# Shared-expert products move from GpSimd to VectorE, TensorE's expert loop is reordered, and attention's score products are 128 columns wide

## The diff under test

- The twelve multiplications of the shared expert are issued by VectorE: blocks 0 to 3 ahead of the first turn, blocks 4 and 5 in turns 1 and 2. GpSimd keeps the gathers and two clears.
- TensorE does shared block 3 where block 4 was, and blocks 4 and 5 inside turns 0 and 1; their PSUM banks change. Inside a turn the order becomes up, next transpose, (shared block), down of the turn before, transpose of silu, and then the shared down products and one-hot products, a turn earlier than before.
- The four 32-column products of `smax` and of `scores` become one of 128 columns. In `project` only the form of the statement differs.
- The third query projection (`rope_mm`) comes after the second `smax`; VectorE does its steps after the first `maxparts`, and SyncE sends the first max row before a stack of queries and before `qout(2)`.

```diff
--- before.py
+++ after.py
@@ -310,6 +310,8 @@
         EARLY = LEAD - RISE // 2
         NMAX = B * NH // 2
         QBANK = (6, 4, 0)
+        SHB = (4, 2, 4, 2, 2, 2)
+        SHFREE = (0, 0, 1, 2, 4, 5)
         NJ = 16
 
         def experts(k):
@@ -428,10 +430,10 @@
             for b in (2, 3):
                 ones(b)
                 stack(b, "k")
+            sp.wait_ge(qp_out[1], 32)
+            maxrow(0)
+            stack(2, "q")
             qout(2)
-            sp.wait_ge(qp_out[1], 32)
-            stack(2, "q")
-            maxrow(0)
             stack(3, "q")
             for b in range(B):
                 if b + 1 < B:
@@ -558,14 +560,6 @@
             pool.iota(IOTT, [[1, T]], base=1, channel_multiplier=0,
                       allow_small_or_imprecise_dtypes=True).then_inc(const_ok, 1)
 
-            def shared(u):
-                n2, f = divmod(u, 3)
-                m = SHF[f][1]
-                dst = SA[0:m, f, n2 * 512:n2 * 512 + 512]
-                pool.wait_ge(sh_th, u + 1)
-                done(pool.tensor_tensor(SGT[0:m, u, :], SGT[0:m, u, :], ths(u)[0:m, :], ALU.mult))
-                pool.tensor_tensor(dst, dst, SGT[0:m, u, :], ALU.mult).then_inc(sh_act, 1)
-
             pool.wait_ge(ix_ok, 1)
             pool.wait_ge(rows_out, 16)
             pool.wait_ge(wts_out, 16)
@@ -582,10 +576,6 @@
                     pool.memset(XBZ, 0.0).then_inc(pad_ok, 1)
                     pool.wait_ge(oh_ok, B)
                     pool.memset(ATZ, 0.0).then_inc(pad_ok, 1)
-                if k == 3:
-                    for u in range(6):
-                        shared(u)
-
             def padded(b):
 
                 if b >= 2:
@@ -694,7 +684,7 @@
                     act.wait_ge(rows_out, 16)
                 n2, f = divmod(u, 3)
                 m = SHF[f][1]
-                b0 = 4 - 2 * (u % 2)
+                b0 = SHB[u]
                 act.activation(ths(u)[0:m, :], PS[0:m, b0, :], ACT.Tanh, scale=0.5).then_inc(act_step, 1)
                 act.activation(SGT[0:m, u, :], PS[0:m, b0, :], ACT.Copy, scale=0.5)
                 act.activation(SA[0:m, f, n2 * 512:n2 * 512 + 512], PS[0:m, b0 + 1, :], ACT.Copy).then_inc(sh_bank, 1)
@@ -704,7 +694,7 @@
             shared(0)
             act.wait_ge(ss_ok, 1)
             act.activation(EX, SS, ACT.Exp).then_inc(ex_ok, 1)
-            for u in range(1, 5):
+            for u in range(1, 4):
                 shared(u)
 
             def xbcopy(k):
@@ -745,14 +735,13 @@
                 ins.then_inc(at_ok, 1)
 
             xbcopy(0)
-            shared(5)
             for k in range(KT0):
                 gate(k)
-                if k >= 1:
-                    atcopy(k - 1)
                 if k + 1 < KT0:
                     xbcopy(k + 1)
-            atcopy(KT0 - 1)
+                if k < 2:
+                    shared(4 + k)
+                atcopy(k)
             for c in range(QC - 1):
                 for s in range(2):
                     cast(QR["parts"], QR["a"], c, s, True)
@@ -955,10 +944,10 @@
                 n2, f = divmod(u, 3)
                 f0, m = SHF[f]
                 if u >= 2:
-                    pe.wait_ge(sh_bank, u - 1)
+                    pe.wait_ge(sh_bank, SHFREE[u])
                 for half in range(2):
                     for k in range(LB):
-                        last = pe.matmul(PS[0:m, 4 - 2 * (u % 2) + half, :],
+                        last = pe.matmul(PS[0:m, SHB[u] + half, :],
                                          SHW[:, k, half * SH + f0:half * SH + f0 + m],
                                          XNT[:, k, n2 * 512:n2 * 512 + 512], start=(k == 0), stop=(k == 1))
                 last.then_inc(sh_pe, 1)
@@ -975,7 +964,6 @@
                                  stop=True, skip_group_check=True)
             last.then_inc(pos_pe, 1)
             shared(2)
-            shared(3)
 
             pe.wait_ge(const_ok, 8)
             for b in range(B):
@@ -993,7 +981,7 @@
             for i in range(4):
                 last = pe.transpose(PS[:, 1, 96 * i:96 * i + 96], IXS[:, i * P:i * P + P], IDF[0:96, 0:96])
             last.then_inc(ixt_pe, 1)
-            shared(4)
+            shared(3)
 
             def xb_turn(k):
                 pe.wait_ge(xg_in[k % 4], 16 * (k // 4 + 1))
@@ -1009,7 +997,7 @@
                 if k >= 1:
                     pe.wait_ge(as_ok, k)
                 else:
-                    pe.wait_ge(sh_bank, 5)
+                    pe.wait_ge(sh_bank, 3)
                 def product(e, j, lhsT, first, final):
                     jj = e % 4
                     return pe.matmul(PS[32 * jj:32 * jj + 32, 4, 0:2 * INTER], lhsT[:, 32 * jj:32 * jj + 32],
@@ -1081,27 +1069,30 @@
                               stop=True, skip_group_check=True)
 
             xb_turn(0)
-            shared(5)
             for k in range(KT0):
                 up(k)
                 if k + 1 < KT0:
                     xb_turn(k + 1)
-                if k == 5:
+                if k < 2:
+                    shared(4 + k)
+                if k >= 1:
+                    down(k - 1)
+                at_turn(k)
+                if k == 4:
                     pe.wait_ge(sh_act, 6)
                     pe.wait_ge(sh_bank, 6)
                     pe.wait_ge(ix_ok, 1)
                     for b in range(4):
                         sharedown(b)
-                if k == 7:
+                if k == 6:
                     for b in range(4, 8):
                         sharedown(b)
-                if k in (6, 8):
-                    first_pair(range(3) if k == 6 else range(3, 7))
-                if k >= 9:
+                if k == 5:
+                    first_pair(range(3))
+                if k == 7:
+                    first_pair(range(3, 6))
+                if k >= 8:
                     first_pair([k - 2])
-                at_turn(k)
-                if k >= 1:
-                    down(k - 1)
             first_pair([KT0 - 2])
             down(KT0 - 1)
             def smax(M):
@@ -1117,11 +1108,9 @@
                     pe.wait_ge(s_max, M - 1)
                 for hh in range(2):
                     for m in range(LB):
-                        for j in range(4):
-                            q0 = m * P + 32 * j
-                            last = pe.matmul(PS[32 * j:32 * j + 32, 4 - 2 * (M % 2) + hh, m * L:m * L + L],
-                                             QST[b % NPLACE][0:NT, 2 * g + hh, q0:q0 + 32],
-                                             KST[b % NPLACE][0:NT, 2 * g + hh, :], start=True, stop=True)
+                        last = pe.matmul(PS[:, 4 - 2 * (M % 2) + hh, m * L:m * L + L],
+                                         QST[b % NPLACE][0:NT, 2 * g + hh, m * P:m * P + P],
+                                         KST[b % NPLACE][0:NT, 2 * g + hh, :], start=True, stop=True)
                 last.then_inc(s_pe, 1)
 
             def maxturn(b):
@@ -1144,10 +1133,14 @@
                     last = combine(k, b)
                 if b % 2 == 1:
                     last.then_inc(mo_pe, 1)
+                if b in (3, 5):
                     pe.wait_ge(ln_ok, LN3 + b // 2)
                     rope_mm(b // 2 - 1, 2, XN, qp_pe, None, QBANK[b // 2 - 1])
             while early:
                 smax(early.pop(0))
+                if early and early[0] == 2:
+                    pe.wait_ge(ln_ok, LN3 + QC - 1)
+                    rope_mm(QC - 2, 2, XN, qp_pe, None, QBANK[QC - 2])
                 if early and early[0] == UN + 1:
                     maxturn(0)
 
@@ -1163,11 +1156,8 @@
                 if H >= 2:
                     pe.wait_ge(p_ok, H - 1)
                 for m in range(LB):
-                    for j in range(4):
-                        k0 = m * P + 32 * j
-                        last = pe.matmul(PS[32 * j:32 * j + 32, H % 2, m * L:m * L + L],
-                                         KST[b % NPLACE][0:SROWS, h, k0:k0 + 32], QST[b % NPLACE][0:SROWS, h, :],
-                                         start=True, stop=True)
+                    last = pe.matmul(PS[:, H % 2, m * L:m * L + L], KST[b % NPLACE][0:SROWS, h, m * P:m * P + P],
+                                     QST[b % NPLACE][0:SROWS, h, :], start=True, stop=True)
                 last.then_inc(st_pe, 1)
 
             def values(Q, m):
@@ -1210,7 +1200,8 @@
 
             def project(b):
                 pe.wait_ge(ot_ok, b + 1)
-                pe.matmul(PS[:, 7, 256:512], WT[:, 3, :], OT, start=True, stop=True).then_inc(wm_pe, 1)
+                last = pe.matmul(PS[:, 7, 256:512], WT[:, 3, :], OT, start=True, stop=True)
+                last.then_inc(wm_pe, 1)
 
             def xturn(b):
 
@@ -1538,6 +1529,16 @@
             for k in range(2):
                 onehot(k)
 
+            def shared(u):
+                n2, f = divmod(u, 3)
+                m = SHF[f][1]
+                dst = SA[0:m, f, n2 * 512:n2 * 512 + 512]
+                dve.wait_ge(sh_th, u + 1)
```

(14 more changed lines are left out.)

## The program it belongs to

```python
# block 0, ffn: h = layernorm(x), 1024 tokens x 256
probs = softmax(masked(h @ gate_w.T)); topk_w, topk_idx = top_k(probs, 6)   # 32 experts, 48 slots each
xb = rows gathered by expert and slot                                       # (32, 48, 256)
g, u = split(einsum('ech,ehf->ecf', xb, w_gate_up))                         # 2 x 176 columns
yb = einsum('eci,eih->ech', silu(g) * u, w_down)
out = weighted sum of each token's 6 rows of yb
gs, us = split(h @ ws_gate_up)                                              # shared expert, 2 x 352
out = out + silu(gs) * us @ ws_down
# block 1, attention, per sequence b and head h
q, k = rope(Wq @ layernorm(x) + bq), rope(Wk @ ctx + bk)                    # 8 channels per head, 256 positions
prob = softmax(q.T @ k / sqrt(8)); x = x + tanh(g) * (Wm @ (prob @ v) + bm)
```

## Baseline

| what | value |
|---|---|
| time, median of 3 runs (lowest to highest) | 482.08 us (481.59 to 488.37) |
| profiled execution: time / span | 482.14 us / 480.4 us |
| TensorE matmul busy | 400.6 us (83%) x4199 |
| VectorE / ScalarE / GpSimd busy | 283.3 (59%) / 147.9 (31%) / 122.5 us (26%) |
| chain that ended last | PE 68%, DVE 13%, DMA 6%, POOL 5%, issue 3%, ACT 2% |
| 140 to 160 us: PE, DVE, POOL busy; granted clock | 13.93, 10.32, 16.11 us; 0.99 |
| 160 to 180 us: the same | 11.35, 7.51, 6.83 us; 0.59 |
| 260 to 280 us: the same | 9.98, 15.78, 0.00 us; 0.63 |
| 320 to 340 us: the same | 19.96, 17.94, 2.77 us; 1.00 |

### One profiled run, no edit

How to read it: one execution, slowest core, us unless ns; L and a number is a source line. 1 busy time by engine, 2 the same in 40 slices (tenths; PEclk the granted TensorE clock), 3 DMA queues, 4 the chain that set the end, 5 groups by cost and what they waited for, 6 DMA issues and landing times.

```text
span 480.4 us, 10155 instructions
## 1 busy us (share of the span) xinstructions
PE 400.6 (83%) x4199; PEld 241.0 (50%) x4199; DVE 283.3 (59%) x564; ACT 147.9 (31%) x327; POOL 122.5 (26%) x209
## 2 busy tenths in 40 slices
PE   0368999669996289987898549899999999899995
PEld 0234444364432037653776235676567645565553
DVE  1756999867716434444465948888789714232212
ACT  1212111012413011020011115788778884321110
POOL 0653777550029801000231000022111231110000
PEclk9998999857999669999899558999999999899999
DMA  6699401011013399600877650644340000000101
GB/s 191 201 279 260 120 33 60 5 44 46 12 37 133 82 319 299 182 1 2 213 121 180 109 124 2 157 84 82 65 87 5 3 5 1 1 0 1 44 0 44
DMA packets 51265, 43.68 MB, mean 91 GB/s; under 512 B 5488, under 2 KB 50068, under 8 KB 51220
## 3 DMA queue, kind: packets, MB, share of 16 engines
q1 hardware_dynamic: 48700, 40.88, 32.6%
q0 software_dynamic: 608, 1.77, 1.2%
q10 hardware_dynamic: 1912, 0.39, 0.4%
HBM read 36.29 MB, written 6.45 MB: 89 GB/s over the span
## 4 chain that ended last, share of the span: by engine, by line
PE 68%; DVE 13%; DMA 6%; POOL 5%; issue 3%; ACT 2%; SPq 1%; DVEq 0%; POOLq 0%
PE PS L1324 7%; PE PS L1066 7%; PE PS L1168 6%; PE PS L1287 6%; PE PS L1183 5%; PE PS L1122 5%; PE PS L1046 3%; PE PS L885 3%; PE PS L886 3%; PE PS L887 3%; DVE MX L1589 3%; PE PS L1015 2%; DMA X<-in_x_dram 2%; PE PS L1080 2%; PE PS L961 2%
## 5 line engine op out<-in xcount | busy, mean ns | idle before, releaser
L1589 DVE TENSOR_REDUCE MX<-PS 128x4 f32<-128x1024 f32 x64 | 77.4, 1219 | 18.9 <-PE PS L1122 18.3
L768 ACT ACTIVATE R<-PS 128x512 f32<-128x512 f32 x128 | 74.0, 598 | 34.0 <-PE PS L1168 31.7
L1168 PE MATMUL PS<-R 75*32 75x256 bf16 x768 | 38.9, 283 | 7.9 <-DMA R<-MR 7.9
L478 POOL TENSOR_TENSOR RSB<-RSA,MH 128x2 f32<-128x2 f32 (+2 forms) x20 | 14.2, 711 | 115.4 <-DVE RSA L1362 61.0
L1183 PE MATMUL PS<-R 128*32 128x256 f32 x512 | 39.3, 383 | 0.9 <-ACT R L777 0.9
L1066 PE MATMUL PS<-R 128*128 128x256 bf16 x288 | 34.6, 281 | 4.6 <-DVE R L1564 2.6
L1122 PE MATMUL PS<-R 72*32 72x256 bf16 x768 | 34.1, 305 | 5.0 <-DVE MX L1589 4.9
L1066 PEld LDWEIGHTS PS<-R 128*128 128x128 bf16 x288 | 28.6, 101 | 11.6 <-DVE R L1564 4.2
L1324 PE MATMUL PS<-WG,R 128*128 128x256 f32 x128 | 33.3, 406 | 1.3 <-DVE R L1763 1.2
L1763 DVE TENSOR_TENSOR R<-PS,R 128x512 f32<-128x512 f32 x16 | 11.0, 690 | 35.7 <-ACT R L835 35.7
L502 POOL TENSOR_TENSOR R<-R 128x1024 f32<-128x1024 f32 x16 | 30.2, 1901 | 6.2 <-PE PS L887 6.1
(11 more groups left out here) (266 smaller groups left out, 709.4 us busy)
## 6 DMA issues: line engine op xcount, KB each, us to landing
R<-kparts_d SPq DMA_DIRECT2D x24, 192.0 KB
WG<-in_L_ffn_w_gate_up_dram SPq DMA_DIRECT2D x6, 704.0 KB, 10.4
R<-in_L_ffn_w_gate_up_dram SPq DMA_DIRECT2D x6, 704.0 KB, 10.2
R<-qparts_d SPq DMA_DIRECT2D x18, 192.0 KB
WD<-in_L_ffn_w_down_dram SPq DMA_DIRECT2D x6, 352.0 KB
R<-in_L_ffn_w_down_dram SPq DMA_DIRECT2D x6, 352.0 KB
R<-kpad_d SPq DMA_DIRECT2D x1, 2048.0 KB, 8.1
kparts_d<-SA SPq DMA_DIRECT2D x4, 384.0 KB, 2.5
```

The costliest lines, as they stand in the source:

```text
L768: act.activation(PX[:, G % 4, H % 2].rearrange("p m n -> p (m n)"), PS[:, H % 2, :], ACT.Exp, scale=sc).then_inc(p_ok, 1)
L1168: last = pe.matmul(PS[32 * j:32 * j + 32, H % 2, m * L:m * L + L], KST[b % NPLACE][0:SROWS, h, k0:k0 + 32], QST[b % NPLACE][0:SROWS, h, :] ...
L1589: dve.tensor_reduce(MX[:, 2 * (M % UN):2 * (M % UN) + 2, :].rearrange("p h m -> p (h m)"), PS[:, bk:bk + 2, :].rearrange("p a n -> p (a n) ...
```

## A guess before measuring

The prediction took TensorE to be starved by GpSimd in the expert loop. Its terms, minus 8, 3, 3, 4 and 5, nothing for merged scores, and plus 4, summed to minus 19 us, thus 463 us, range 453 to 473.

## Measured

Change in run time: -3.7%.

The changed kernel takes 462.37 us (median of 10 runs, 461.54 to 467.50), the kernel before 482.98 us (10 runs, 476.84 to 488.37). The ratio is 0.963, 95% interval 0.9582 to 0.9678: about 3.7% faster. A run more than 1.5% above the fastest of its kernel counts as slow; the ratios leave such runs out and the medians keep them, so that the two can differ by up to 3 us. The profiled execution took 461.83 us with a span of 460.1 us, 20.3 us less than the 480.4 us of before.

A forecast was written before the change was run, and what follows sets the result against it.

The forecast's parts named there:

- The gather and the slow clock behind it: Expert loop: with the products off GpSimd, gathers run ahead; minus 8 us of TensorE idle time, minus 3 of slow clock.
- The index stage: Ahead of the expert loop: one shared block leaves the stretch where VectorE waited 5.42 us for index products; minus 3 us.
- Waits inside the turns: Expert loop: the last two shared blocks and the down products fill TensorE's waits for VectorE; minus 4 us.
- The start of attention: First row maxima: rope steps and query stack come later, one projection is overlapped; minus 5 us.
- The merged score products bring nothing.: Attention's score products: one of 128 columns takes 0.109 us, four of 32 columns 0.11; no gain.
- VectorE's load and the weights: Expert loop: VectorE's added 8 us, and TensorE perhaps waiting for expert weights fetched in a shorter time; plus 4 us.

## Looking back

### Why the prediction was right

The forecast was 463 us (453 to 473), and 462.37 us was measured. The sum was right; its terms were not all. That it came within 1 us is in part luck: the wide score products cost 3 to 4 us that the sum put at nothing, the 4 us set aside for VectorE and the weights hardly showed, and 2.9 us of the profiled gain came by chance ahead of all changed work.

**The main cause.** In the expert loop TensorE waits far less for gathers and for VectorE, because the shared expert's products have left GpSimd and because TensorE's turn has been put in another order; neither does it alone. From VectorE's index copy (the rows' indices leave PSUM, just ahead of the first gather) to attention's first row maximum the profiled kernel takes 112.54 us instead of 126.65, which is 14.1 of the 20.3 us by which its span shrank. With the twelve products put back on GpSimd the changed kernel took 480.54 us: by the medians all of the gain but 2.7 us was gone, since the fifth gather then left at 166.82 us and TensorE stood for 13.15 us. With the products moved to VectorE and nothing else, the kernel before got only 6 us faster (477.28 us, by the ratio 8.5). The two parts need each other:

| index copy to first row maximum | old TensorE order | new TensorE order |
|---|---|---|
| products on GpSimd | 126.65 us | 132.34 us |
| products on VectorE | 120.21 us | 112.54 us |

(The right column also has the moved query projection, worth 1.4 us of it; the width of the score products does not matter there, 112.56 us with narrow ones.) The new order alone makes the stretch longer: the sixth shared block now ends in turn 1, and GpSimd's clearing of a buffer, its fourth gather (20.6 us behind the index copy, where it was 10.1) and the products behind it wait for that block. Each cell is one profile; two profiles of the old loop with the products on GpSimd differ by 1.2 us (126.65 and 127.83).

**The gather and the slow clock behind it, forecast -11 us.** The mechanism was right, the size was not by itself. Moving the products alone took the 8.2 us of waiting for gathers down to 0.3, but VectorE then stood in the way, with 9.0 us of waits for silu and 2.6 us for the weighted rows, and the stretch shrank by 6.4 us. The forecast took this term as independent of the order, and it is not.

**The index stage, forecast -3 us.** Measured -3.3: one shared block less stands ahead of the index products, and VectorE waits 2.09 us for them instead of 5.42.

**Waits inside the turns, forecast -4 us.** Mis-sized. With the order inside a turn put back, the changed kernel took 471.35 us, 9.0 more, and the stretch 9.3 us more. In the old order the transpose of silu came before the down product of the turn before, so that VectorE's weighting (1.7 us) and silu followed each other while TensorE waited; with it the last three transposes of silu start 5.52 and 4.98 us apart, in the changed kernel 3.69 and 4.76. TensorE's idle gaps also cost clock: the granted clock over the stretch is 0.98 in the changed kernel, 0.93 with the old order in the turn, 0.92 in the kernel before. The Trainium skill, TensorE: Matmul & The Clock Gate, section "Why this matters for your kernels", advises to leave TensorE no idle gaps between bursts of products; the traces agree: over this stretch the profiles in which TensorE is idle for about 9 us have a granted clock of 0.98 or 0.99, and those with 14 to 23 us of idle time 0.89 to 0.94.

**The start of attention, forecast -5 us.** Measured -5.4 from the first row maximum to the first shifted scores. With this part put back the stretch took 20.43 us instead of 15.36. Part of it is lost in the next stretch: to the first projection the changed kernel takes 35.33 us and the one with the old start 33.39, so that over both 3.1 us are left. With the start put back the whole kernel took 471.57 us, 9.2 more; the profile places 4.6 of them at the edit, and the rest is open. TensorE has idle gaps while the first maxima are taken, its granted clock falls to 0.50 (the 1.2 GHz level), and by the windows it is back at about 273 us in the changed kernel, 17 us after the first shifted scores; in the kernel before it is back 10 us after them. That the early start alone causes this is not shown: of three other kernels with the new start, two took only 33.04 us (narrow score products) and 33.19 us (products on GpSimd) for this stretch, at a granted clock of 0.82 and 0.81, and one, with TensorE's old order, 35.35 us at 0.77 like the changed kernel. Windows of the changed kernel (us, then busy us of PE, PEld, DVE, ACT, POOL; granted clock, DMA share, GB/s):

```profile
252.00:256.00 4.00, 1.20 (x5) 0.59 (x5) 2.87 (x6) 0.97 (x2) 0.00 (x0) 0.50 0.39 58
...
268.00:272.00 4.00, 4.00 (x18) 1.73 (x17) 1.98 (x2) 1.58 (x3) 0.00 (x0) 0.50 0.00 0
272.00:276.00 4.00, 3.94 (x31) 1.88 (x30) 2.55 (x7) 1.77 (x3) 0.00 (x0) 0.83 0.00 0
276.00:280.00 4.00, 3.87 (x43) 1.99 (x43) 4.00 (x6) 3.70 (x9) 0.00 (x0) 1.00 0.03 6
```

**"The merged score products bring nothing."** This step failed. It compared one wide product with four narrow ones, 0.109 against 0.11 us, and that comparison holds. It left out the neighbours. The value products between the score products are 32 columns wide, and a switch between the widths costs TensorE 0.10 to 0.14 us. For a pair of heads with nothing else between values and scores that is up to 0.24 us; where a 128-column transpose or projection stands there, the narrow scores switch too, and the wide ones cost at most 0.03 us more. For one sequence of sixteen heads it comes to 0.49 us. With the wide products alone the kernel before took 486.20 us, ratio 1.0062 (1.0027 to 1.0096), and without them the changed kernel took 458.48 us where it takes 462.37. This part of the change costs 3 to 4 us, of which 1.6 to 2.4 show between the first and the last projection. The Trainium skill, TensorEngine Tiling (Array Packing), section "Key Properties", says that a change of tiling mode drains TensorE. By that rule the trace agrees: between two blocks of value products the extra time stands at the switches, while the score products themselves take the same time.

**VectorE's load and the weights, forecast +4 us.** Hardly any of it showed. TensorE waits 0.9 us for silu in the loop, and the longest of these waits, 0.62 us, ends behind two shared products of VectorE (0.61 and 0.69 us in the chain). In the changed kernel no wait of TensorE for expert weights stands among its waits from 136 to 300 us. VectorE even got rid of a burden: while GpSimd multiplied, a VectorE product of 128x4 took 1.24 us, and in the changed kernel it takes 0.15.

Added up by place: for the index stage and the loop -18 us were forecast and -17.4 measured, for the start of attention -5 and -5.4, for all that gives time back +4 and +5.4, which was not VectorE's load or the weights. Of the 5.4, 4.4 lie in attention up to the last projection, where the wide products and the clock stand, and 1.0 behind it in unchanged code, at a granted clock of 0.94 instead of 0.98. The other 2.9 of the profiled 20.3 us lie ahead of all changed work and are chance; the medians of ten runs each differ by 20.6 us.

### What to carry to other kernels

Before work is moved off an engine, look for what stands behind it in that engine's queue (here a gather), and then for what the engine that takes it over does next in the chain: the move paid 6 to 9 us alone and 18 us once TensorE's order left VectorE time. A merged product is to be costed together with its neighbours: four narrow tiles that run side by side are as fast as one wide product, and where narrow products come directly before and after it, keeping the same width is faster. Time won by an earlier start is counted only after the stretch in which TensorE still runs at the lower clock: here 5.4 us at the first shifted scores were 2.6 us at the first projection.

### What the runs showed of the hardware that had not been expected

- A switch between products of 128 and of 32 columns costs 0.10 us one way (wide scores to narrow values, 0.32 against 0.22 us) and 0.14 us the other (0.57 against 0.43). Four 32-column products that run side by side take 0.11 us, the same as one of 128 columns. The step shows in the expert loop too: sixteen 32-column down products take 0.89 us to narrow up products behind them (kernel before, 187.05 to 187.94 us) and 1.00 us to the 88-column transpose of silu (changed kernel, 162.80 to 163.80 us). The new order inside a turn has two such switches more per turn than the old one, which had both transposes side by side.
- While GpSimd multiplies in SBUF, some VectorE operations on SBUF take over 1 us more (a 128x256 product 1.49 us at 152.96 us, 0.42 to 0.48 in the changed kernel); its weighting products that read PSUM stay at 0.48 us. In the kernel before, with GpSimd multiplying:

```profile
147.60 1.35 POOL L567 TENSOR_TENSOR SA<-SA,R 128x512 f32<-128x512 f32 x1
147.73 1.24 DVE L1570 TENSOR_TENSOR WTMP<-R,MSK 128x4 f32<-128x4 f32 x1
```

and in the changed kernel, with GpSimd idle:

```profile
138.88 0.15 DVE L1571 TENSOR_TENSOR WTMP<-R,MSK 128x4 f32<-128x4 f32 x1
```

The Trainium skill, GPSIMD Engine Reference, section "Key points", names VectorE instructions with two SBUF inputs, and those in a 2-port perf mode, as the ones that contend with GpSimd for the SBUF interfaces; the 1.24 us of this 128x4 product agree with it.
- The time of unchanged code ahead of the change differs by about 3 us from one execution to another (the write of the token rows at about 102.8 or at 105.4 to 106.4 us), so one profile against another is not enough for effects of that size.
